# A decoder layer on one core: variances out of the last self batch, the splits ahead of GpSimd's roots, and SP as issuer of the split queries' transfers

## The chip, the cores and the metric

The program runs on one core of a Trainium2 chip. Five engines of the core work side by side, each on its own list of instructions: TensorE (PE in the rows, PEld for its weight loads), VectorE (DVE), ScalarE (ACT), GpSimd (POOL) and SyncE (SP), which here only issues transfers. They meet at semaphores: an instruction waits until a counter has reached a value, and counts another one up when it is done. The metric is the device time of one execution in microseconds; lower is better. The granted clock is the share of TensorE's full clock that the chip gave in a stretch: 1.00 is 2.4 GHz, 0.50 is 1.2 GHz.

## The reference

One decoder layer in float32 with 16 batches of 112 tokens, 256 wide: self attention, cross attention to 375 context rows of width 192, and a mixture of experts. What the change touches is the seam of the first two.

```python
x = x + self_attn(layernorm(x))          # 16 heads of 16; ends in a layernorm of its own
q = layernorm(x) @ Wq + bq               # from here: cross attention, per batch
k, v = ctx @ Wk + bk, ctx @ Wv + bv
attn = softmax(q k^T * HEAD_DIM ** -0.5)
x = x + (attn v) @ Wo + bo
x = x + experts(layernorm(x))            # top 2 of 8
```

`layernorm(x)` is `(x - mean) / sqrt(var + eps)`, so the cross attention of a batch needs that batch's row variances after self attention is through with it.

## The kernel before

Self attention goes over 16 batches, one after the other, and then cross attention does the same. `Batch(i, u)` is number `2 i + u`; `u` picks one of two buffers. Each engine has its own list, written by hand: first and last batches stand apart and the middle ones in hardware loops (`Fori`) of two batches. Nothing reorders the lists, so the order of the code is the order of work.

In a self batch VectorE makes four joins (`join`, L1325 and L1330: scores plus bias, and their maxima), ScalarE the exponentials of each (`exps`, L628), TensorE the products. Two batches late, VectorE adds the normalised result to the row `X` and takes its statistics (`row_stats`, L1230). `variances(lo, hi)` makes variances of them (L1364, one instruction a batch, and L1366), and GpSimd turns these into `rstd` by a power of -0.5 (L538, L546). The result of a self batch also goes through a root of its own, `root_res` on GpSimd (L490), which waits for VectorE's `self_res`; `self_norm` waits for it.

The first cross batch is prepared within the last self batch: `xrows` (VectorE normalises `X`), `turn_xrows` (TensorE transposes, L952), `xcopy_hsT` (ScalarE copies, L697), `proj_xq` (TensorE, L959), `take_xq` (VectorE adds the bias, L1285). The keys go by `proj_xk` (L971) and `xcopy_k` (ScalarE, L705 and L706) in two halves. Scores are made in bf16 from three parts that sum to the float32 number: GpSimd splits keys and queries into them (`split`, L511, L513, L515; `split_keys` per half, `split_queries`). The parts then go out to DRAM and come back in another layout: `k_spread` (issued by SP, L371) and `q_spread` (issued by ScalarE, L690, in `spread_queries`), read back by six transfers each as the first half of the heads' keys (L380), the queries (L385) and the other half of the keys (L388), all issued by SP. The semaphores `k_split` and `q_split` say that a split is done, `k_out` and `q_out` that the parts are in DRAM, `st_a` that the first keys and the queries are back, `st_b` the other keys. `load_context` (SP, L363) loads the context of the next batch, for `proj_xk`.

A cross batch has 16 heads. Each step `n` makes the scores of one head (`xscore`, L994), whose maximum VectorE takes (L1444), and eight heads later the scores again with the maximum in them (`xagain`, L1014; it counts `x2_done`), of which ScalarE makes exponentials (`xexp`, L678). The preparation of the next batch is spread over the steps: keys and `turn_xrows` at 0 to 2, `proj_xq` at 3, and `spread_queries` on ScalarE at 7. SP may overwrite a buffer when `x2_done` tells that the batch before last is through. Between cross batches 0 and 1 GpSimd still owes the root of self batch 15, and VectorE the last four variances.

## Time and profile before

| | |
|---|---|
| three runs without a profile | 1046.75, 1050.91, 1056.75 us; median 1050.91 |
| profiled execution | 1060.76 us, its span 1058.3 us |
| granted TensorE clock over the span | 0.915 |
| busy share of the span | TensorE 86%, its weight loads 63%, VectorE 53%, ScalarE 40%, GpSimd 36% |
| bytes moved | 99.61 MB, 94 GB/s over the span |

The rows come from the profiled execution, and times in them count from the start of its span. Self attention lies between about 55 and 304 us, cross attention between 312 and 696, the experts behind. Busy shares are averages over these three; the time of the seam, from 283 to 380 us, has to be read from that stretch alone. SPq and ACTq are the issues of transfers by SP and ScalarE.

### The profile page before, as it was taken

The numbers are of one execution on the slowest core, as the hardware profiler recorded it, in microseconds if no ns is written. First come the engines' busy times: TensorE is split into PE (matmuls) and PEld (weight loads), VectorE is DVE, ScalarE is ACT, GpSimd is POOL, SyncE is SP. The second block draws the span as 40 slices with busy tenths as digits, with TensorE's granted clock in tenths as the row PEclk, the third lists the DMA queues.
The fourth block names the chain that finished last, engine by engine and source line by source line (L and its number), as shares of the span: only waits on it lengthen the run. The fifth ranks groups of instructions, "written<-read, shape, count | busy, mean of one in ns | idle before, by whom it ended". The sixth has DMA issues, their size and how long they took to land.

```text
span 1058.3 us, 22816 instructions
## 1 busy us (share of the span) xinstructions
PE 911.5 (86%) x6890; PEld 669.2 (63%) x6891; DVE 559.6 (53%) x1776; ACT 418.2 (40%) x980; POOL 376.1 (36%) x548
## 2 busy tenths in 40 slices
PE   0789999999866999998888999863699999999996
PEld 0667777777544666666666666653567667667764
DVE  3348777778726366667767667735422222222221
ACT  1735555455512344455555455521022323323321
POOL 3743434433523222234322234010134444444442
PEclk9979999999966588999999999965599999999998
DMA  9100000000043445445566554349824444444342
GB/s 219 22 1 2 0 1 0 0 0 0 0 97 82 99 88 117 100 96 107 123 122 124 99 96 107 76 150 390 299 70 109 118 119 110 108 127 113 105 128 44
DMA packets 72289, 99.61 MB, mean 94 GB/s; under 512 B 23096, under 2 KB 59464, under 8 KB 72232
## 3 DMA queue, kind: packets, MB, share of 16 engines
q1 hardware_dynamic: 50880, 85.43, 30.5%
q0 software_dynamic: 6720, 9.18, 5.3%
q10 hardware_dynamic: 14656, 4.59, 1.7%
q8 instruction: 17, 0.28, 0.1%
q14 instruction: 16, 0.13, 0.0%
HBM read 78.67 MB, written 20.49 MB: 94 GB/s over the span
## 4 chain that ended last, share of the span: by engine, by line
PE 56%; DVE 11%; issue 10%; POOL 10%; ACT 7%; DMA 2%; ACTq 1%; SPq 1%; DVEq 1%; POOLq 1%
PE banks L1180 11%; PE banks L1199 10%; PE banks L819 4%; PE banks L981 4%; POOL big L511 3%; POOL big L513 3%; PE banks L854 3%; PE banks L971 3%; PE banks L1191 3%; ACT big L628 2%; PE banks L1026 2%; POOL big L515 2%; PE banks L1014 2%; PE banks L994 2%; PE banks L866 2%
## 5 line engine op out<-in xcount | busy, mean ns | idle before, releaser
L1444 DVE TENSOR_REDUCE big<-banks 112x1 f32<-112x375 f32 x256 | 134.8, 542 | 86.7 <-PE banks L994 86.1
L678 ACT ACTIVATE big<-banks 125x336 f32<-125x336 f32 x256 | 110.6, 453 | 86.5 <-PE banks L1014 72.6
L1180 PE MATMUL banks<-big,xT 128*128 x280 | 127.9, 600 | 1.1 <-DVE xT L1635 0.6
L1199 PE MATMUL banks<-big,work 128*128 x560 | 126.8, 379 | 0.8 <-ACT work L777 0.8
L1643 DVE TENSOR_TENSOR work<-banks,work 128x512 f32<-128x512 f32 x70 | 45.3, 686 | 142.3 <-DMA work<-in_b 132.8
L511 POOL TENSOR_TENSOR big<-big 128x375 f32<-128x375 f32 (+1 forms) x48 | 38.7, 805 | 220.5 <-ACT big L706 219.7
L1014 PEld LDWEIGHTS banks<-big,work 108*125 108x125 bf16 x768 | 86.5, 146 | 42.3 <-ACT big L678 27.2
L1199 PEld LDWEIGHTS banks<-big,work 128*128 128x128 f32 x560 | 103.7, 190 | 14.2 <-issue 1.5
L994 PE MATMUL banks<-work,big 96*112 96x375 bf16 x256 | 92.0, 360 | 22.7 <-DVE big L1444 13.0
L772 ACT ACTIVATE work<-work 128x512 f32<-128x512 f32 x70 | 43.0, 630 | 170.0 <-DVE work L1643 170.0
L1014 PE MATMUL banks<-big,work 108*125 108x112 bf16 x768 | 90.3, 229 | 20.4 <-ACT big L678 20.3
L628 ACT ACTIVATE big<-big 112x112 f32<-112x112 f32 x256 | 78.3, 377 | 66.7 <-DVE big L1330 66.7
L819 PE MATMUL banks<-big 128*128 (+1 forms) x640 | 86.5, 290 | 5.2 <-DVE big L1289 4.3
L819 PEld LDWEIGHTS banks<-big 128*128 128x128 f32 x640 | 80.6, 203 | 8.8 <-DVE big L1289 4.7
L1180 PEld LDWEIGHTS banks<-big,xT 128*128 128x128 f32 x280 | 51.1, 193 | 53.0 <-issue 53.0
L1026 PE MATMUL banks<-big 125*32 125x112 f32 x1536 | 80.3, 281 | 0.3 <-ACT big L678 0.2
L584 POOL DMA_INDIRECT out<-ys,si x35 | 56.5, 1614 | 29.1 <-POOL ys L576 29.1
L466 POOL TENSOR_TENSOR big<-big 128x224 f32<-128x224 f32 x64 | 38.5, 631 | 79.3 <-DVE big L1289 73.2
L684 ACT CAST big<-banks 12x448 bf16<-12x448 f32 x64 | 33.6, 525 | 81.0 <-PE banks L1001 80.6
L981 PE MATMUL banks<-big 96*125 96x256 f32 x192 | 61.3, 449 | 4.8 <-DVE big L1439 4.8
L994 PEld LDWEIGHTS banks<-work,big 96*112 96x112 bf16 x256 | 35.1, 137 | 46.6 <-DVE big L1444 24.8
L777 ACT COPY work<-banks 128x512 f32<-128x512 f32 x70 | 37.7, 589 | 68.0 <-PE banks L1191 68.0
(187 smaller groups left out, 1581.4 us busy)
## 6 DMA issues: line engine op xcount, KB each, us to landing
work<-in_b SPq DMA_DIRECT2D x35, 640.0 KB, 3.7
work<-k_spread SPq DMA_DIRECT2D x192, 93.8 KB, 3.4
big<-in_w SPq DMA_DIRECT2D x16, 1024.0 KB, 13.4
k_spread<-big SPq DMA_DIRECT2D x32, 281.2 KB, 3.2
big<-q_spread SPq DMA_DIRECT2D x96, 56.0 KB, 3.3
big<-in_ctxT SPq DMA_DIRECT2D x16, 281.2 KB, 3.5
q_spread<-big ACTq DMA_DIRECT2D x32, 84.0 KB, 2.7
X<-in_x SPq DMA_DIRECT2D x4, 448.0 KB, 5.6
```

The lines of the kernel that those rows point to most:

```text
L511: pool.tensor_tensor(x, x, parts[:, 0], ALU.subtract).then_inc(split_step, 1)
L584: pool.indirect_dma_start(out, bass.IndirectOffsetOnAxis(si[u][:], 0), ys[u][:], None, compute_op=ALU.add).then_inc(added[u], 16)
L628: e = act.activation(prob[k][:, a, :], score[k][:, a, :], ACT.Exp, bias=nmax[k][:, a:a + 1], scale=-1.0)
L678: act.activation(xprobT[n % 8][:], bank[2 + n % 2][0:KBS, 0:KB * S], ACT.Exp, scale=SCALE).then_inc(xexp_done, 1)
L819: m = pe.matmul(where[:, c * S:c * S + S], w[:, kk, c * P:c * P + P], hsT_all[:, kk, bass.ds(b.n * S, S)], start=(kk == 0), stop=(kk == DC ...
L981: m = pe.matmul(v_bank(kb, first), cT[b.u][:, kk, kb * KBS:kb * KBS + KBS], xw_v[:, kk, :], start=(kk == 0), stop=(kk == 1))
L994: pe.matmul(bank[j][0:S, 0:KV], qst[b.u][0:STACK, n, :], kst[b.u][0:STACK, n, :], start=True, stop=True).then_inc(xs_done, 1)
L1014: m = pe.matmul(bank[2 + n % 2][0:KBS, kb * S:kb * S + S], kst[b.u][:, n, kb * KBS:kb * KBS + KBS], qst[b.u][:, n, :], start=True, stop=True)
L1026: m = pe.matmul(bank[6][STRIP * j:STRIP * j + STRIP, a * S:a * S + S], xv[b.u][:, kb, a * HPG + j, :], xprobT[(a * HPG + j) % 8][:, kb * S ...
L1180: m = pe.matmul(bank[2 + k][:, :], xT[j.u][:, c, :], w1[:, at(e), c, k * HALF:(k + 1) * HALF].rearrange("p e f -> p (e f)"), start=(c == 0 ...
L1199: m = pe.matmul(bank[6 + j.u][:, 0:D], hidT[j.u][:, f, :], w2[:, at(e), f, :].rearrange("p e d -> p (e d)"), start=(f == 0), stop=(f == FC ...
L1444: dve.tensor_reduce(nmax_x[:, n:n + 1], bank[n % 2][0:S, 0:KV], AX.X, ALU.max, negate=True).then_inc(xmax_done, 1)
```

## The change

Four things. VectorE's `variances` for the first batches leave the last self batch; eleven instead of twelve now stand in two places between loops, six and five, for which the loop over the self batches becomes three; five remain in the first cross batch. GpSimd splits the queries of cross batch 0 ahead of the root of self batch 14, and keys and queries of cross batch 1 ahead of the root of self batch 15. In the last self batch TensorE's `turn_xrows` and `proj_xq` and ScalarE's `xcopy_hsT` stand earlier. And `q_spread` is issued by SP in `spread`, behind a wait for `q_split`, instead of by ScalarE; `load_context` moves behind the queries' loads. (The wait for `fill_set` and the `compute_val` lines move nothing: that semaphore has been set since the start of the program.)

```diff
@@ -44,7 +44,8 @@
 ROUND = 1.5 * 2.0 ** 23
 FIRST, SECOND, MIDDLE, LAST, DRAIN = range(5)
 V_STEPS = (7, 9, 13)
-EARLY = B - 4
+EARLY = B - 5
+EARLIER = 6
 HALF = FF // 2
 FH = FC // 2
 
@@ -370,10 +371,16 @@
                         sp.wait_ge(st_b[b.u], b.i * len(TERMS) * 16)
                     sp.dma_start(k_spread[b.u, :, c * P:c * P + P, :].rearrange("t p k -> p t k"), kparts[:, :, c, :]
                                  ).then_inc(k_out[c], 16)
-                if not first:
+                sp.wait_ge(q_split, b.n + 1)
+                for c in range(DC):
+                    sp.dma_start(q_spread[:, c * P:c * P + P, :].rearrange("t p s -> p t s"), qparts[:, :, c, :]
+                                 ).then_inc(q_out[c], 16)
+                if not first:
+                    if not isinstance(b.n, int):
+                        sp.compute_val((b.n + 1) * 16)
+                        sp.compute_val((b.n - 1) * H)
+                    sp.wait_ge(fill_set, 1)
                     sp.wait_ge(x2_done, (b.n - 1) * H)
-                if not last:
-                    load_context(b.next())
                 for c in range(DC):
                     sp.wait_ge(k_out[c], (b.n + 1) * 16)
                 for k, (_, kp) in enumerate(TERMS):
@@ -384,6 +391,8 @@
                 for k, (qp, _) in enumerate(TERMS):
                     sp.dma_start(qst[b.u][k * HD:(k + 1) * HD], q_spread[qp].rearrange("(d h) s -> d h s", h=H)
                                  ).then_inc(st_a[b.u], 16)
+                if not last:
+                    load_context(b.next())
                 for k, (_, kp) in enumerate(TERMS):
                     sp.dma_start(kst[b.u][k * HD:(k + 1) * HD, H // 2:],
                                  k_spread[b.u, kp].rearrange("(d h) k -> d h k", h=H)[:, H // 2:]).then_inc(st_b[b.u], 16)
@@ -425,7 +434,7 @@
         @block.gpsimd
         def _(pool):
             def root(k):
-                pool.wait_ge(s_ve, k + 1)
+                pool.wait_ge(s_ve, k)
                 pool.tensor_tensor(rstd[:], ve[:], neghalf[:], ALU.pow).then_inc(s_rstd, 1)
 
             pool.memset(fill[:], 0.0).then_inc(fill_set, 1)
@@ -441,7 +450,7 @@
                 pool.memset(vm[u][:, :, HD:HD + 1], 1.0).then_inc(consts, 1)
                 pool.memset(xv[u][:, :, :, HD:HD + 1], 1.0).then_inc(consts, 1)
             pool.wait_ge(consts, 13)
-            root(0)
+            root(1)
 
             pool.wait_ge(c_in, 5 * 16)
             with pool.Fori(0, B // 2) as i:
@@ -534,20 +543,22 @@
                 split_queries(b)
                 add_xbo(b)
 
-            pool.wait_ge(s_ve, 2)
+            pool.wait_ge(s_ve, 3)
             pool.tensor_tensor(rstd[:, 0:EARLY], ve[:, 0:EARLY], neghalf[:, 0:EARLY], ALU.pow).then_inc(s_rstd, 1)
             split_keys(Batch(0, 0), True)
+            split_queries(Batch(0, 0))
             root_res(Batch(B // 2 - 1, 0))
-            split_queries(Batch(0, 0))
             add_xbo(Batch(0, 0))
+            split_keys(Batch(0, 1), False)
+            split_queries(Batch(0, 1))
             root_res(Batch(B // 2 - 1, 1))
-            split_batch(Batch(0, 1))
-            pool.wait_ge(s_ve, 3)
+            add_xbo(Batch(0, 1))
+            pool.wait_ge(s_ve, 4)
             pool.tensor_tensor(rstd[:, EARLY:B], ve[:, EARLY:B], neghalf[:, EARLY:B], ALU.pow).then_inc(s_rstd, 1)
             with pool.Fori(1, B // 2) as i:
                 for u in range(2):
                     split_batch(Batch(i, u))
-            root(3)
+            root(5)
 
             def held(count):
 
@@ -661,14 +672,13 @@
                 if last:
                     xcopy_k(x0, 1, True)
                 copy_pT(b, 1)
-                exps(b, 3)
                 if last:
                     xcopy_hsT(x0, True)
+                exps(b, 3)
                 copy_pT(b, 2)
                 copy_pT(b, 3)
                 if last:
                     copy_oT(b)
-                    spread_queries(x0)
 
 
 
@@ -683,12 +693,6 @@
                 act.wait_ge(m_turned, b.n * NHG + a + 1)
                 act.copy(qst[b.u][STACK:FULL, a * HPG:(a + 1) * HPG, :],
                          max_bank().unsqueeze(1).broadcast_to([MROWS, HPG, S])).then_inc(m_ready, 1)
-
-            def spread_queries(b):
-                act.wait_ge(q_split, b.n + 1)
-                for c in range(DC):
-                    act.dma_start(q_spread[:, c * P:c * P + P, :].rearrange("t p s -> p t s"), qparts[:, :, c, :]
-                                  ).then_inc(q_out[c], 16)
 
             def xcopy_hsT(b, first=False):
                 act.wait_ge(x_hs_turned[b.u], b.i + 1)
@@ -731,8 +735,6 @@
                             xcopy_hsT(b.next())
                         if n == 3:
                             xcopy_k(b.next(), 1, False)
-                        if n == 7:
-                            spread_queries(b.next())
                     if place != FIRST:
                         if n == 12:
                             xcopy_oT(b.prev())
@@ -922,20 +924,20 @@
                 scores(b, 3)
                 if not first:
                     turn_att(b.prev())
+                if last:
+                    pe.wait_ge(xk_ready[0], DC)
+                    turn_xrows(x0, None)
                 turn_probs(b, 1)
                 if not last:
                     proj_v(b.next())
                 else:
-                    pe.wait_ge(xk_ready[0], DC)
-                    turn_xrows(x0, None)
+                    proj_xq(x0)
                 weigh(b, 1)
                 if not first:
                     proj_o(b.prev())
                 turn_probs(b, 2)
                 if not last:
                     proj_vs(b.next())
-                else:
-                    proj_xq(x0)
                 weigh(b, 2)
                 turn_probs(b, 3)
                 if last:
@@ -1382,8 +1384,6 @@
             def self_batch(b, first, last, norm):
                 x0 = Batch(0, 0)
                 join(b, 0)
-                if last:
-                    variances(0, EARLY)
                 join(b, 1)
                 if not last:
                     take_qe(b.next(), False)
@@ -1509,9 +1509,12 @@
             self_batch(Batch(0, 0), True, False, False)
             self_batch(Batch(0, 1), False, False, False)
             self_batch(Batch(1, 0), False, False, True)
-            with dve.Fori(1, B // 2 - 1) as i:
-                self_batch(Batch(i, 1), False, False, True)
-                self_batch(Batch(i + 1, 0), False, False, True)
+            for lo, hi, seen in ((1, 4, 0), (4, 6, EARLIER), (6, 7, EARLY)):
+                if seen:
+                    variances(0 if seen == EARLIER else EARLIER, seen)
+                with dve.Fori(lo, hi) as i:
+                    self_batch(Batch(i, 1), False, False, True)
+                    self_batch(Batch(i + 1, 0), False, False, True)
             self_batch(Batch(B // 2 - 1, 1), False, True, True)
             take_xv(b0, 0, True)
             take_xv(b0, 1, True)
```

GpSimd's list from the end of the self loop to the first cross loop, before and after. L490 (now L499) is the root of a self batch, L511 to L515 (now L520 to L524) are a split, 128x375 of keys and 128x224 of queries:

```order
L538 TENSOR_TENSOR rstd<-ve,neghalf 112x12 [waits s_ve]
...
L511 TENSOR_TENSOR big<-big 128x375 [waits xk_ready0]
L513 TENSOR_TENSOR big<-big,ones 128x375 [waits split_step]
L515 TENSOR_TENSOR big<-big 128x375 [waits split_step]
L490 TENSOR_TENSOR rstd<-ve,neghalf 112x1 [waits ln_ve]
L511 TENSOR_TENSOR big<-big 128x224 [waits xq_ready0]
...
L530 TENSOR_TENSOR X<-X,big 112x256 [waits x_hs]
L490 TENSOR_TENSOR rstd<-ve,neghalf 112x1 [waits ln_ve]
L511 TENSOR_TENSOR big<-big 128x375 [waits k_out0,xk_ready1]
```

```order
L547 TENSOR_TENSOR rstd<-ve,neghalf 112x11 [waits s_ve]
...
L520 TENSOR_TENSOR big<-big 128x224 [waits xq_ready0]
L522 TENSOR_TENSOR big<-big,ones 128x224 [waits split_step]
L524 TENSOR_TENSOR big<-big 128x224 [waits split_step]
L499 TENSOR_TENSOR rstd<-ve,neghalf 112x1 [waits ln_ve]
L539 TENSOR_TENSOR X<-X,big 112x256 [waits x_hs]
L520 TENSOR_TENSOR big<-big 128x375 [waits k_out0,xk_ready1]
...
L524 TENSOR_TENSOR big<-big 128x224 [waits split_step]
L499 TENSOR_TENSOR rstd<-ve,neghalf 112x1 [waits ln_ve]
```

Each root, which waits for `ln_ve`, now stands behind the query split that it stood ahead of, and the second one behind a whole batch's splits.

SP's list for the first two cross batches, before and after:

```order
L371 DMA k_spread<-big 128x3x375 x2
L363 DMA big<-in_ctxT 96x2x375
L380 DMA work<-k_spread 16x3000 x6
L385 DMA big<-q_spread 16x1792 x6
L388 DMA work<-k_spread 16x3000 x6
```

```order
L372 DMA k_spread<-big 128x3x375 x2
L376 DMA q_spread<-big 128x3x112 x2
L387 DMA work<-k_spread 16x3000 x6
L392 DMA big<-q_spread 16x1792 x6
L364 DMA big<-in_ctxT 96x2x375
L397 DMA work<-k_spread 16x3000 x6
```

Two issues come in ahead of the key loads, and the context falls behind the query loads.

ScalarE's list at steps 5 to 9 of the first cross batch, before and after:

```order
L647 COPY big<-banks 128x224 [waits o_done,att_turned]
L684 CAST big<-banks 12x448 [waits m_turned]
L690 DMA q_spread<-big 128x3x112 [waits q_split]
L690 DMA q_spread<-big 128x3x112
L678 ACTIVATE big<-banks 125x336 [waits xpv_done0,x2_done]
```

```order
L658 COPY big<-banks 128x224 [waits o_done,att_turned]
L694 CAST big<-banks 12x448 [waits m_turned]
L688 ACTIVATE big<-banks 125x336 [waits xpv_done0,x2_done]
L688 ACTIVATE big<-banks 125x336 [waits x2_done]
L694 CAST big<-banks 12x448 [waits m_turned]
```

The wait for `q_split` and the two issues are gone from the place ahead of the first exponential.

## Rows read from the trace of the kernel before

**Rows 1.** Busy time by stretch: from:to, length; the engines' busy; granted clock, DMA share, GB/s.
```profile
286.90:300.60 13.70, 11.91 (x52) 7.65 (x52) 6.31 (x25) 6.34 (x18) 5.12 (x6) 0.50 0.19 54
...
344.90:371.00 26.10, 25.89 (x153) 17.19 (x153) 10.14 (x26) 9.79 (x22) 7.59 (x10) 0.50 0.44 99
378.30:674.40 296.10, 265.36 (x2654) 188.76 (x2653) 200.93 (x547) 150.44 (x351) 98.27 (x130) 0.97 0.53 111
```

**Rows 2.** TensorE in time order: start, length, instruction, [idle before, releaser].
```profile
288.06 2.87 PE L971 MATMUL banks<-big 96*128 96x375 f32 x4 [2.03 <-ACT big L706]
...
296.27 2.05 PE L897 MATMUL banks<-big 128*112 128x256 f32 x4
...
312.60 0.53 PE L994 MATMUL banks<-work,big 96*112 96x375 bf16 x1 [8.06 <-DMA big<-q_spread]
...
329.90 0.37 PE L994 MATMUL banks<-work,big 96*112 96x375 bf16 x1 [1.17 <-DVE big L1444]
336.46 0.57 PE L1014 MATMUL banks<-big,work 108*125 108x112 bf16 x3 [6.19 <-ACT big L678]
```

**Rows 3.** The chain of waits, at the second cross batch: start, length, what.
```profile
341.76 3.06 DMA big<-q_spread
```

**Rows 4.** GpSimd in time order, from the last self batch on.
```profile
302.88 0.54 POOL L490 TENSOR_TENSOR rstd<-ve,neghalf 112x1 f32<-112x1 f32 x1 [4.97 <-DVE ve L1359]
...
304.72 0.61 POOL L515 TENSOR_TENSOR big<-big 128x224 bf16<-128x224 f32 x1
...
326.84 0.55 POOL L490 TENSOR_TENSOR rstd<-ve,neghalf 112x1 f32<-112x1 f32 x1 [20.84 <-DVE ve L1359]
...
334.30 0.61 POOL L515 TENSOR_TENSOR big<-big 128x224 bf16<-128x224 f32 x1
```

**Rows 5.** ScalarE in time order, over the same stretch.
```profile
285.87 1.22 ACT L628 ACTIVATE big<-big 112x112 f32<-112x112 f32 x4 [0.92 <-DVE big L1330]
...
322.42 0.57 ACT L706 ACTIVATE big<-banks,big 128x375 f32<-128x375 f32 x1
...
335.96 0.79 ACT L678 ACTIVATE big<-banks 125x336 f32<-125x336 f32 x2 [10.69 <-issue]
```

**Rows 6.** Issues of transfers by ScalarE and SP in a middle cross batch.
```profile
504.72 0.92 ACTq L690 DMA_DIRECT2D q_spread<-big  x2
...
503.47 0.38 SPq L363 DMA_DIRECT2D big<-in_ctxT  x1
506.07 2.65 SPq L380 DMA_DIRECT2D work<-k_spread  x6
509.19 2.64 SPq L385 DMA_DIRECT2D big<-q_spread  x6
```

**Rows 7.** TensorE's waits from 378.3 to 674.4 us: total, times, longest.
```profile
PE banks L1014 <- ACT big L678: 13.9, 13, 1.1
```

**Rows 8.** VectorE in time order, in the last self batches.
```profile
267.14 0.62 DVE L1325 TENSOR_TENSOR big<-banks,big 112x448 f32<-112x448 f32 x1 [1.30 <-PE banks L854]
...
283.19 0.90 DVE L1364 BATCH_NORM_AGGREGATE mv<-stat 112x2 f32<-112x6 f32 x12
...
300.78 0.69 DVE L1285 TENSOR_TENSOR big<-banks,big 128x224 bf16<-128x224 f32 x2 [5.86 <-PE banks L959]
```

**Rows 9.** SP's issues for the first cross batch.
```profile
301.20 2.65 SPq L380 DMA_DIRECT2D work<-k_spread  x6
308.00 2.63 SPq L385 DMA_DIRECT2D big<-q_spread  x6
```

**Rows 10.** TensorE at the start of two cross batches in the middle.
```profile
493.83 0.36 PE L994 MATMUL banks<-work,big 96*112 96x375 bf16 x1
...
494.25 1.53 PE L971 MATMUL banks<-big 96*128 96x375 f32 x4
...
516.02 0.32 PE L994 MATMUL banks<-work,big 96*112 96x375 bf16 x1
```

**Rows 11.** Transfers by issue: engine, count, size of each, median us to landing.
```profile
big<-in_ctxT SPq DMA_DIRECT2D x16, 281.2 KB, 3.5
```

## Prediction

> **What bounds the kernel now.** I read the granted clock by stretch first, then the chain of waits over the handover from self to cross attention, then the engines around it, then one cross batch from the middle. TensorE is the bound: in the cross batches between 378.3 and 674.4 us it is busy 265.36 of 296.10 us, and the clock is 0.97 there, near the upper level (2.4 GHz) [rows 1]. Around the handover it is another picture. From 286.9 to 300.6 us and again from 344.9 to 371 the clock is 0.50 (1.2 GHz) while TensorE is busy 25.89 of 26.10 us in the second [rows 1]: the same matmuls at twice the time. What went before is idling. TensorE waits 2.03 us for ScalarE's copy of the first key half (ends 288.06), 8.06 us for the first batch's queries to land (ends 312.60), 6.19 us for an exponential (ends 336.46) [rows 2], and the second batch's first scores come with the landing at 341.76 + 3.06 = 344.8 us [rows 3].
>
> Who is late? Queries: GpSimd has them ready to split, but its next instruction is a root that waits 4.97 us for VectorE's variance of self batch 14; only then come the splits, which end at 305.33 [rows 4]. For the second batch the root of self batch 15 blocks it for 20.84 us; the splits end at 334.91 [rows 4]. ScalarE stands behind that: it is to issue the split queries' transfers, and its next exponential starts at 335.96 after 10.69 us [rows 5]. That is TensorE's 6.19 us. In the middle of the cross stage the same seat costs less but every time: the two issues take 0.92 us at 504.72 [rows 6], and TensorE waits for ScalarE's exponential 13 times, 13.9 us in all, 1.07 each [rows 7].
>
> **The change, part by part.** The sum runs against the profiled execution, 1060.76 us (span 1058.3).
>
> *Variances.* Twelve aggregates leave the last self batch: 0.90 us plus the add, some 1.0 us between two joins at 283.19 [rows 8]. ScalarE's exponentials waited 0.92 us for the later join [rows 5], and the key copy for which TensorE waited 2.03 us stands behind them; so TensorE goes on about 1.0 us sooner, at 287.1. Eleven aggregates now stand between loops, where VectorE idles 1.30 us for TensorE before each join [rows 8]; six cost 0.45 us and an add, so nothing. Without that cover, or if starting the two new loops costs more than the idle, it is 0 to 1 us twice; I take 0. GpSimd's root has 11 columns instead of 12 and waits for nothing.
>
> *Queries first.* They were ready at 300.78 + 0.69 = 301.47 us [rows 8]. 1.0 us falls away with the variances, and TensorE's 2.05 us projection [rows 2] now comes behind the query projection, against which ScalarE's copies move ahead one after the other (about 0.7 us, an estimate; its last exponentials start 0.3 us later for it, with the whole wait for the landing as cover): ready at about 299.2. The root is no longer in front: the split (303.42 to 305.33, 1.9 us [rows 4]) ends at 301.1, 4.2 us sooner.
>
> *SP's list.* A new wait for the split stands on SP, and behind it are all its loads. Two issues (0.92 us by [rows 6]) end at 302.0. Six key loads, which were issued from 301.20 while nobody waited, now stand between: 2.65 us, to 304.7; six query loads, 2.63 us, to 307.3 [rows 9]. The last is issued at 306.9 and lands 2.4 us later (308.00 + 2.63 to 312.60, less one issue) to 3.06 us [rows 3], at 309.3 to 310.0. I take 309.8: the first cross batch starts 2.8 us sooner, not 4.2, for SP's issuing is late next.
>
> *Second batch.* Its second key half is copied at 322.99 [rows 5], now 320.2. GpSimd needs 7.5 us for two key splits and a query split (327.39 to 334.91 [rows 4]), so 2.8 for a key half; the last key split ends at 323.0, the queries at 324.9, and only then the root of batch 15, which VectorE wants some 17 us into the batch. SP: 324.9 + 0.92 + 2.65 + 2.63, then 3.06 less one issue, is 333.7. TensorE itself: 309.8 + 17.3 us to the head that starts at 329.90 [rows 2], and six of sixteen heads at the later pace of 22.19 us a batch [rows 10], 8.3 us: 335.4. TensorE is the later one, and ScalarE's wait is gone. Against 344.8 that is 9.4 us sooner, all told. The second batch took 33.5 us (to 378.3) at the lower level. Here is the largest unknown: what clock it gets when the 6.19 us of idling are gone. The bounds are 22.2 (full level) and 33.5 us; I take 23.7, near the first: 22.19 and 1.5 us for one short stretch at the lower level (an estimate from the 7.6 us that all such stretches of the later batches cost, below). Third batch: 335.4 + 23.7 = 359.1, so 19.2 us sooner.
>
> *Thirteen later batches.* ScalarE loses the two issues: the gap of 13.9 us has no more cause. SP takes them over while it waits for the keys to land: the split ends at 504.72, so SP is through at 505.64 and its key loads began at 506.07 [rows 6]. Nothing is pushed. What is moved past is the context of the next batch: issued at 503.47 before, now behind the last query load at 511.4 (509.19 + 2.64, less one issue of 0.4) [rows 6]. It lands 3.5 us later by the median [rows 11], 514.9; TensorE wants it 0.42 us into the batch, which then starts at 516.02 - 1.07 = 514.95 [rows 10]. So it is nearly even, to a few tenths: I take 0.1 us a batch, 12.6 us net, with 0 and 13.9 as bounds. Then the stretches at the lower level: 296.1 - 13 x 22.19 = 7.6 us over the full pace [rows 1, 10]. Each follows some idling, most of it this gap; I take 5 us back. That is 17.6 us.
>
> For the moved issues one rule speaks against the change. The Trainium skill, DMA: Bandwidth & Descriptors, section Rules for kernel authors, says that spreading transfers over several issuing engines brings no bandwidth, since all use the same 16 DMA engines, and saves only the sequencer's issue time. By it the move gives that saving up: SP's list grows by 0.92 us a batch, a loss of up to 13 x 0.92 = 12 us if SP's list were the bound, where the rows above give a gain of 12.6.
>
> **Sum.** 19.2 + 17.6 = 36.8 us: 1060.76 - 36.8 = 1024.0. The profiled execution lies 9.85 us over the median of 1050.91 and above all three runs, so runs without a profile may have less of the lower level to win back. If the offset stays whole, it is 1014.1; if what is won includes it, 1024.0. I say 1019.
>
> **Rivals.** *The clock stays low in the second batch.* For: 25.89 of 26.10 us busy did not raise it [rows 1], and idling of 5 us or more before the first batch remains, as do VectorE's waits (1.17 us before 329.90 [rows 2]). Against: the 6.19 us went right before that stretch. Then the 33.5 us stay: 1019 + 9.8 = 1029, and up to 1035 if the third batch starts low too. It gets 0.22, since the row just named shows a busy TensorE that did not get the clock back. The Trainium skill, TensorE: Matmul & The Clock Gate, section What's actually happening, holds that activity releases the throttle; by it this rival would get next to no chance, and that row does not agree.
>
> *The gap moves.* Context or queries land later than TensorE is ready, and the 1.07 us reappear as a wait at each batch's start. For: the margin computed above is under half a microsecond. Against: the queries no longer share the queue with a context ahead of them. It gives back 12.6 us, with the 5 us of clock 17.6: 1032 to 1037. 0.13.
>
> *Slower.* The same wait, larger: the context goes behind twelve loads on one queue. It decides at a landing of 4.0 us (514.95 + 0.42 less the issue at 511.4). To lose the 32 us won, each of 14 batches would have to wait 2.3 us, a landing of over 6 us, and idling of 2.03 us was followed by the lower level for 13.7 us [rows 1, 2]: then 1055 to 1070. The 3.5 us speak against it. 0.05.
>
> *More.* If the 2.03 us, now about 1.0, no longer bring the clock down at 287 us, the queries come some 4 us earlier still (an estimate: the 13.7 us at the lower level are 6.8 at the upper, and a part of them is ScalarE's); with the whole offset, about 1008. 0.08.
>
> **How the numbers follow.** Forecast 0.52, the rest as given. 1019 is the forecast. The range of 1004 to 1037 leaves out the slower rival, the far ends of the first two, and a little below. A measurement of this kernel tells about 1% from no change, 10.5 us. Faster by more needs under 1040.4: forecast, more, clock, and nearly all of the moved gap, 0.89; within 1%, 0.06; slower, 0.05.
>
> **What would show it.** Right: no instruction of ScalarE waits near 335 us; GpSimd's second root comes behind the splits; the first cross scores start near 310, the second batch near 335, the third near 359; the 13 waits on ScalarE gone; periods near 21.2 us. Wrong: a clock of 0.50 after 335 us, a DMA as releaser of the first matmuls of a cross batch or of the key projection behind them, or a self stage longer than before.

## The result, and the profile after

The changed kernel takes 1040.51 us (median of 15 executions, 1029.63 to 1048.65) against 1050.42 us (15, 1046.18 to 1056.94) beside it. The ratio counts undisturbed executions alone, those no more than 1.5% above the fastest beside them: it is 0.989 (interval 0.986 to 0.992, fourteen executions), and beside later experiments it was 0.982 (0.976 to 0.987, two of four; the profile of 1043.74 us, the second in the table below, is of one left out) and 0.978 (0.974 to 0.982, five of six). It is faster by 1 to 2%, where 3% was forecast, and the first figure lies above the range. The profiled execution took 1038.0 us, span 1036.0, granted clock 0.926.

Stretches of the changed kernel, in the columns of [rows 1]: the handover, the first cross batch, the second, the thirteen behind, the rest.

```profile
288.00:303.00 15.00, 11.65 (x51) 7.15 (x51) 6.92 (x27) 5.94 (x17) 6.72 (x10) 0.54 0.11 38
311.80:338.90 27.10, 24.19 (x112) 16.43 (x112) 18.70 (x55) 7.71 (x17) 9.25 (x12) 0.63 0.50 119
338.90:373.00 34.10, 33.59 (x209) 22.78 (x206) 14.69 (x45) 12.16 (x28) 7.60 (x10) 0.53 0.32 76
373.00:652.00 279.00, 257.46 (x2653) 184.96 (x2652) 201.03 (x547) 148.86 (x351) 98.29 (x130) 0.99 0.52 117
652.00:1036.00 384.00, 337.54 (x1636) 242.03 (x1634) 119.19 (x274) 100.13 (x183) 130.42 (x176) 0.90 0.47 138
```

The thirteen later batches take 279.0 us for 296.1. The second still takes 34.1 us at a clock of 0.53, as it took 33.4 (344.9 to 378.3) in the profile of before. TensorE in time order, as [rows 2]:

```profile
289.18 2.77 PE L973 MATMUL banks<-big 96*128 96x375 f32 x4 [1.11 <-ACT big L710]
...
298.44 2.05 PE L961 MATMUL banks<-hsT,big 128*128 128x112 f32 x8 [0.87 <-ACT hsT L701]
...
311.80 0.53 PE L996 MATMUL banks<-work,big 96*112 96x375 bf16 x1 [2.50 <-DMA big<-q_spread]
...
327.12 0.56 PE L996 MATMUL banks<-work,big 96*112 96x375 bf16 x1 [0.68 <-DVE big L1444]
```

The waits of 2.03 and 8.06 us have become 1.11 and 2.50; the one of 6.19 us for ScalarE is gone. Yet from 326.9 us on TensorE is at the lower level again, among waits for VectorE of 0.30, 0.54 and 0.68 us:

```profile
326.90:371.20 44.30, 42.79 (x250) 29.04 (x251) 22.30 (x68) 15.24 (x35) 9.90 (x13) 0.50 0.43 103
```

The profile of before has a stretch of the same length at that level. It begins inside the 6.19 us wait, which starts at 330.3:

```profile
331.30:375.70 44.40, 38.65 (x230) 26.09 (x230) 20.21 (x58) 14.96 (x33) 12.63 (x17) 0.50 0.52 114
```

GpSimd and SP, as [rows 4, 9]: the second splits end and the root stands behind them, with no wait; the six key loads stand between the split queries' issues and the query loads.

```profile
326.20 0.61 POOL L524 TENSOR_TENSOR big<-big 128x224 bf16<-128x224 f32 x1
326.77 0.56 POOL L499 TENSOR_TENSOR rstd<-ve,neghalf 112x1 f32<-112x1 f32 x1
```
```profile
303.25 0.90 SPq L376 DMA_DIRECT2D q_spread<-big  x2
304.26 2.75 SPq L387 DMA_DIRECT2D work<-k_spread  x6
307.12 2.68 SPq L392 DMA_DIRECT2D big<-q_spread  x6
309.83 0.42 SPq L364 DMA_DIRECT2D big<-in_ctxT  x1
```

TensorE's waits from 373 to 652 us, as [rows 7], and the context's landing, as [rows 11]:

```profile
PE banks L996 <- DVE big L1444: 9.5, 26, 0.6
PE banks L983 <- DVE big L1439: 4.6, 13, 0.4
PE banks L973 <- DMA big<-in_ctxT: 3.4, 6, 1.0
PE banks L996 <- DMA big<-q_spread: 0.7, 1, 0.7
```
```profile
big<-in_ctxT SPq DMA_DIRECT2D x16, 281.2 KB, 3.8
```

The thirteen waits for ScalarE are gone; six short ones for the context and one for the queries stand in their place, and two kinds for VectorE, which the second profile of before shows too (below).

### The profile page after: what moved, and what is told of

Read it like the earlier page. It is cut to its first block, busy times and chain, and to the rows that moved or that the text cites. A ratio compares the mean times of both kernels' runs of the same rounds, so it can differ in the third digit from the quotient of the medians.

```text
span 1036.0 us, 22789 instructions
## 1 busy us (share of the span) xinstructions
PE 907.7 (88%) x6890; PEld 668.0 (64%) x6891; DVE 559.7 (54%) x1777; ACT 416.9 (40%) x980; POOL 375.3 (36%) x548
## 4 chain that ended last, share of the span: by engine, by line
PE 57%; DVE 14%; issue 8%; ACT 6%; DMA 5%; POOL 5%; SPq 4%; DVEq 1%; POOLq 0%; ACTq 0%
PE banks L1182 11%; PE banks L1201 10%; PE banks L821 4%; PE banks L973 4%; PE banks L983 3%; PE banks L856 3%; PE banks L1193 3%; ACT big L639 2%; DMA big<-in_ctxT 2%; PE banks L996 2%; PE banks L1028 2%; DVE big L1444 2%; PE banks L1016 2%; SPq L387 2%; DVE big L1332 2%
## 5 line engine op out<-in xcount | busy, mean ns | idle before, releaser
L520 POOL TENSOR_TENSOR big<-big 128x375 f32<-128x375 f32 (+1 forms) x48 | 38.5, 802 | 218.2 <-ACT big L710 215.1
L821 PEld LDWEIGHTS banks<-big 128*128 128x128 f32 x640 | 80.7, 204 | 10.3 <-DVE big L1291 6.2
## 6 DMA issues: line engine op xcount, KB each, us to landing
big<-in_w SPq DMA_DIRECT2D x16, 1024.0 KB, 13.2
```

The source lines that it names most:

```text
L821: m = pe.matmul(where[:, c * S:c * S + S], w[:, kk, c * P:c * P + P], hsT_all[:, kk, bass.ds(b.n * S, S)], start=(kk == 0), stop=(kk == DC ...
```

## The experiments

*Theory A*: the later batches gain what the change frees, and what the handover could gain is lost because TensorE, after its idling there, runs the second cross batch at the lower level. The rivals are in each expectation. In the table, "first" is the first product of the cross stage, counted from VectorE's first reciprocal of the self stage (84.55 us in the profile of before, 86.84 in that of after), since the preparation ahead of it varies by some 4 us between executions; then the spans of the first, second and thirteen later batches with the second's granted clock. The median is that of all n executions.

```
kernel                        first  1st   2nd  clock  13 later  median us (n)   ratio
before, profile shown         228.1  32.3  33.4  0.54   296.1    1050.42 (15)
before, 2nd and 3rd profile   228.1  32.8  27.1  0.75   289.0
                              227.1  31.5  27.5  0.75   298.6
changed, profile shown        225.0  27.1  34.1  0.53   279.0    1040.51 (15)    0.989
changed, 2nd and 3rd          224.5  27.5  34.2  0.52   283.6    1038.66 (4)     0.982
                              221.6  26.8  27.1  0.74   282.7    1030.57 (6)     0.978
SP issues only                229.1  31.4  27.3  0.74   282.7    1042.73 (12)    0.993
order only, two profiles      224.2  26.4  27.6  0.74   288.9    1042.22 (12)    0.993
                              225.7  27.5  34.4  0.52   293.6
context first, two profiles   223.9  26.4  28.2  0.74   279.6    1035.55 (6)     0.989
                              225.2  27.5  34.3  0.52   281.3
context first, two batches    224.1  26.5  23.3  0.89   288.7    1035.79 (4)     0.989
queries halved to ScalarE     226.8  27.6  34.4  0.52   283.6    1043.58 (1)
filled: both places           221.9  24.6  26.7  0.76   282.3    1026.14 (6)     0.979
filled: handover, twice       221.9  24.6  23.3  0.89   281.4    1023.14 (4)     0.978
                              221.9  24.9  27.4  0.73   283.2    1023.91 (6)     0.972
filled: self batch alone      222.0  26.5  27.5  0.73   280.5    1029.64 (4)     0.980
filled: first cross batch     222.2  27.1  34.4  0.52   277.2    1030.86 (4)     0.983
filled both, context first    224.3  23.4  22.3  1.00   277.3    1025.91 (4)     0.980
before, filled                226.3  28.5  27.5  0.73   293.2    1044.42 (10)    0.995
```

**The two halves of the change.** First the old order with SP issuing the split queries and the context behind them:

```diff
...
-                        if n == 7:
-                            spread_queries(b.next())
...
```


> The kernel before with one part of the change alone: SP issues the split queries' transfers and the context load goes behind the query loads; variances, GpSimd's order and TensorE's order are as before. Theory A (the change is worth what it takes out of the middle of the cross stage, and the seam's gain is eaten by the lower clock level in the second cross batch): most of the gain is here, 8 to 11 us of the 12 that the whole change measures, 1039 to 1042 us, ratio 0.990 to 0.993; ScalarE's 13 waits gone, the second batch still starting at a landing of the queries near 344 us. Rival B (the gap only moved to the context's landing, so the middle of the cross stage gives nothing, and the measured gain is the seam's): no difference, 1048 to 1052 us.

0.993 (0.990 to 0.996): the ratio lies at the edge of A's figure, but the gain is 6.6 us between the medians where 8 to 11 were expected. The thirteen waits for ScalarE are gone, and 6.6 us in eight waits for the context have come. Then everything but that, ScalarE still issuing:

> The whole change but for its SP part: ScalarE issues the split queries' transfers as in the kernel before and SP's list is the one of before; variances, GpSimd's order and TensorE's order are changed. Theory A: the first two cross batches start some 5 us sooner, the second still runs at the lower level, and the 1.07 us gaps stay: 1044 to 1049 us, ratio 0.994 to 0.999. Rival B: the whole gain, 1037 to 1041 us.

0.993 (0.990 to 0.995): more than expected, and a miss for A, by which the handover's gain is nearly all lost. Its second batch had a clock of 0.74, and TensorE's waits from 362 to 650.9 us are still ScalarE's:

```profile
334.40:362.00 27.60, 26.28 (x209) 18.01 (x206) 15.09 (x45) 11.72 (x28) 7.62 (x10) 0.74 0.37 91
```
```profile
PE banks L1017 <- ACT big L681: 13.9, 13, 1.1
...
```

So both halves gain, each some 0.7%; together they would make 1.5%, which lies among the 1.1, 1.8 and 2.2% measured for the whole.

**The context's place.** Changed kernel, context's load back ahead of the key loads:

```diff
+                if not last:
+                    load_context(b.next())
                 for c in range(DC):
                     sp.wait_ge(k_out[c], (b.n + 1) * 16)
```


> The whole change, with the context load back at its place ahead of the key loads. Theory A: TensorE's 3.4 us of waits for the context in the thirteen later batches go, and the queries land 0.5 us later, so 1 to 3 us off the changed kernel, 1037 to 1039 us. Rival B: 10 us or more off it, under 1031 us.

0.989 (0.985 to 0.992), the ratio that the changed kernel had beside its own run of before (the median, 1035.55 us, lies under the 1037 to 1039 expected). TensorE's waits from 363 to 642.6 us show why there is no more in it:

```profile
...
PE banks L996 <- DMA big<-q_spread: 4.1, 6, 1.5
```

The waits for the context (3.4 us, six, beside 0.7 us for the queries) turn into as many for the queries (4.1 us): the sum of the two stays, whichever goes first.

**Filling TensorE's idle time.** Matmuls of 64 columns whose results nobody reads, to a PSUM bank that is free at that time, in the last self batch, in the last wait (448 columns), and ahead of five heads of the first cross batch:

```diff
+                    pe.wait_ge(s_read[1], 2 * B - 1)
+                    busy(3, P, 8)
                     proj_xk(x0, 1, True)
...
+            busy(4, STACK, 6, 448)
             over_batches_and_drain(pe, cross_batch)
...
+                    if place == FIRST:
+                        busy(4, STACK, {6: 2, 7: 4, 9: 5, 11: 1, 12: 4}.get(n, 0))
```


> The whole change, with matmuls added whose results nobody reads, in TensorE's waits of the last self batch (8, 10 and 6 of them), between self and cross (6 of 448 columns) and ahead of steps 6, 7, 9, 11 and 12 of the first cross batch. They add work and take none away. Theory A: the idling of the seam is what brings the lower level in the second cross batch; with it filled the 44 us stretch at 0.50 and the two of 13.7 us ahead of it are gone, 12 to 20 us off the changed kernel, 1021 to 1029 us. Rival C (the lower level there does not depend on the idling that the added matmuls fill): no gain, 1039 to 1045 us, the stretch at 0.50 as long as before.

1026.14 us, 0.979 (0.974 to 0.983): inside A's figure, though the second batch, which A has at the upper level, still took 26.7 us at 0.76. Each place alone:

> The changed kernel with idle-filling matmuls only in the last self batch and the handover (to a PSUM bank that nothing reads), none inside the first cross batch. Theory A (idling at the handover puts TensorE on the lower level, and the second batch's stretch follows from it): both 13.7 us stretches ahead of the first cross batch go and the second batch's stretch shrinks to under 25 us; ratio to the kernel before 0.975 to 0.985, nearly that of the filling in both places (0.979). Rival B (the sub-microsecond waits on VectorE inside the first cross batch set the stretch in the second): the handover speeds up by about 3 us but a stretch of 30 to 45 us stays in the second batch; ratio 0.984 to 0.990.

> The changed kernel with idle-filling matmuls only ahead of steps 6, 7, 9, 11 and 12 of the first cross batch, none at the handover. Theory A: the stretches of 13.7 us at the handover stay and the second batch's stretch stays at 30 to 45 us; ratio 0.987 to 0.992, as the changed kernel. Rival B: the handover stays as it was, but the second batch's stretch falls to under 25 us; ratio 0.975 to 0.983.

The handover: 0.978 (0.972 to 0.983), an interval that overlaps with the unfilled kernel's beside it (0.976 to 0.987). The first cross batch: 0.983 (0.978 to 0.987), with a second batch of 34.4 us at 0.52, as A has it; the ratio lies under A's figure, but so does the unfilled kernel's beside it, 0.982. No gain shows. The handover and both cross batches of the former, then its time up to and behind the next fall:

```profile
288.00:303.00 15.00, 13.76 (x115) 10.51 (x115) 6.00 (x21) 5.05 (x13) 6.44 (x9) 1.00 0.37 96
305.70:330.30 24.60, 20.75 (x111) 14.21 (x111) 19.22 (x55) 7.59 (x17) 9.29 (x12) 0.75 0.58 130
330.30:353.60 23.30, 21.81 (x208) 15.25 (x205) 15.30 (x45) 11.50 (x28) 7.56 (x10) 0.89 0.39 96
283.00:318.10 35.10, 30.48 (x203) 21.23 (x199) 19.80 (x67) 12.69 (x34) 17.04 (x21) 1.00 0.36 89
318.10:335.20 17.10, 15.62 (x82) 10.40 (x82) 11.24 (x38) 5.81 (x13) 2.43 (x3) 0.50 0.56 116
```

After 35 us at the upper level TensorE falls in the first cross batch, among waits for VectorE of 1.01, 0.54 and 0.69 us: idling at the handover is not needed for a fall there. At 1.00 instead of 0.54 in the handover, the queries are ready sooner, and the first product comes 3.1 us earlier (221.9 for 225.0). But the unfilled kernel's third profile, in which the lower level began only at 293.0 us (207.8 after the reciprocal, against 202.5 in the profile shown), has it at 221.6:

```profile
288.00:293.00 5.00, 3.52 (x28) 1.95 (x26) 4.65 (x20) 2.58 (x8) 3.04 (x4) 1.00 0.17 58
293.00:303.00 10.00, 7.99 (x46) 5.44 (x47) 2.00 (x8) 3.34 (x9) 4.71 (x8) 0.50 0.37 95
```

The filling makes the early product regular, and no earlier than some unfilled executions have it. Now without the filling in the last wait:

> The changed kernel with filling in the last self batch alone, none in the wait for the queries' landing. If the small waits of the last self batch start the run of stretches: as with filling in the whole handover, both 13.7 us stretches gone, ratio 0.975 to 0.983. If the wait for the queries (2.3 to 4.6 us in the profiles, lengthened as TensorE arrives sooner) is enough by itself: a stretch of 10 to 14 us from that wait on and 20 to 45 us in the second batch, ratio 0.983 to 0.989.

0.980 (0.972 to 0.988), 222.0 us to the first product: the filling of the last self batch is enough for that. TensorE still fell, 2.8 us ahead of the wait for the queries (3.48 us, from 303.1), and stayed at the lower level through it:

```profile
300.30:303.10 2.80, 2.80 (x8) 1.70 (x6) 0.00 (x0) 0.25 (x1) 0.00 (x0) 0.51 0.85 206
303.10:306.60 3.50, 0.05 (x1) 0.00 (x1) 0.76 (x2) 0.00 (x0) 0.00 (x0) 0.50 0.53 129
```

The first batch had 0.76, and the second took 27.5 us. So the ratio is that of the first alternative, the lengths at the lower level (13.7 us around the wait, 20.4 in the second batch) are those of the second, and the wait did not start the fall: neither is borne out whole. Filling with the context first:

> The changed kernel with the next context's load back ahead of the key loads and the filling in both places. If the two effects add, the quiet batches lie 20.9 to 21.5 us apart without the half-microsecond waits on the context, and the handover runs at the full level: 1018 to 1028 us, ratio 0.970 to 0.980, at best 0.5% under the filling alone (0.979). If the context's place is worth nothing: 0.977 to 0.981.

0.980 (0.975 to 0.986), which does not tell the two alternatives apart. Its profile is the one with a second batch wholly at the upper level, and the shortest of all spans, 1014.5 us; two other executions took 1024.04 and 1027.79 us, so that is possible and not certain.

```profile
332.60:354.90 22.30, 19.93 (x212) 14.02 (x204) 16.09 (x47) 11.97 (x29) 7.58 (x10) 1.00 0.51 118
```

**Was the profile of before an ordinary one?** The forecast was made from one execution with a clock of 0.915. Both kernels again, unaltered:

> The changed kernel once more, unaltered, beside the others on this chip. If the second batch's stretch varies from execution to execution, this profile shows it at another length than 44.4 us (17 to 40 us) and a span shorter by about half the difference; if it belongs to the program, it is 44 us again. Ratio 0.986 to 0.992 either way.

> The kernel before, unaltered, for a second profile. The executions of it without a profile show a median granted clock near 0.933, against 0.915 in the profiled one from which the forecast was made. If that execution had stretches at the lower level that the usual one has not, this profile shows a clock of 0.925 to 0.938, a second cross batch with under 30 us at the lower level instead of 44.4 and fewer short ones behind it, and a span of 1044 to 1050 us; the changed kernel's loss is then that it has in nearly every execution what the kernel before has in few. If not: 0.91 to 0.92 again, near 1058 us.

> The same once more, for the spread between executions: clock 0.925 to 0.938 and a span of 1044 to 1050 us if the profile behind the forecast was an exception, 0.91 to 0.92 and near 1058 us if not.

The first of before:

```profile
347.30:374.40 27.10, 25.88 (x205) 17.89 (x206) 14.50 (x41) 11.65 (x27) 7.61 (x10) 0.75 0.44 100
374.40:663.40 289.00, 257.77 (x2653) 183.57 (x2652) 200.82 (x547) 150.11 (x351) 98.22 (x130) 1.00 0.54 114
```
```profile
PE banks L1014 <- ACT big L678: 13.9, 13, 1.1
PE banks L994 <- DVE big L1444: 9.5, 26, 0.6
PE banks L981 <- DVE big L1439: 4.8, 13, 0.6
```

It took 1048.55 us at a clock of 0.937: the second batch 27.1 us, and thirteen later ones at 22.2 us each, with the same waits as in [rows 7] but none of the short falls to the lower level. The other (1055.47 us, 0.927, span over the 1050 expected) has the 27.5 us and some of the falls. So the order of before can run its second batch in 27 us, as two of its three profiles do. The changed kernel's second profile showed 34.2 us, as the first; its ratio, 0.982, is lower than expected.

**The clock's price without the change.** The kernel before, filled in its last self batch and in the 8 us wait:

> The kernel before, its order untouched, with idle-filling matmuls in its last self batch and in its 8 us wait at the handover. Theory A (the clock is a cost of its own at the handover, not of the new order): the stretches there and most of the second batch's go, 10 to 16 us gained, ratio 0.985 to 0.990, at a granted clock of 0.94 to 0.95. If filling only pays with the new order: 0.993 to 1.000.

0.995 (0.993 to 0.998), 5.5 us between the medians, less than A's 10 to 16: a miss; the ratio lies in the range of the other alternative, with an interval that leaves out 1. The handover ran without a fall, but the second batch still had 0.73. The wait of 6.19 us for ScalarE inside the first batch [rows 2] had not been filled.

**Does SP's issuing end last?** In the changed kernel ScalarE issues three of the six query loads for the first cross batch.

```diff
+                    for k, (qp, _) in enumerate(TERMS):
+                        if k >= 3:
+                            act.dma_start(qst[0][k * HD:(k + 1) * HD], ...)
```


> The changed kernel with three of the six query loads of the first cross batch issued by ScalarE, idle there, instead of SyncE. If SyncE's issuing is what ends last ahead of the first cross batch, as forecast: the first product starts 1.0 to 1.4 us sooner than in the changed kernel (225.0 us from the start of the self stage), at 223.6 to 224.0. If the landing of the split queries or TensorE's clock ends last: 224.6 to 225.2.

226.8 us: later than either figure. SP and the landing, from the chain of waits:

```profile
303.41 1.76 SPq L387
...
307.99 4.11 DMA big<-q_spread
```

The changed kernel's, in the same view:

```profile
309.37 2.29 DMA big<-q_spread
```

One key load took 1.76 us to issue instead of 0.42, ahead of ScalarE's first issue, so SP's last query load went out no sooner behind the split's end than before (301.90 to 307.99, 303.24 to 309.37: 6.1 us in both), and it took 4.11 us to land instead of 2.29. Whether SP's issuing ends last was not settled by it; the landing can take back what issuing wins.

**Rule or chance in the second batch?** Two more profiles, and the context ahead in the first two batches only:

> The changed kernel with the next context's load ahead of the key loads in the first two cross batches alone. If the context behind the query loads is what lengthens the second batch's stretch at the lower level: that stretch falls to 20 to 30 us, the batch takes 27 to 29 us instead of 34, and the ratio is 0.3 to 0.7% under the changed kernel's, 0.979 to 0.985. If it is chance or the order alone: 34 us again, ratio 0.983 to 0.989.

> The changed kernel with the context's load ahead of the key loads in every batch, a second profile. If its shorter second batch was no chance: 26 to 30 us between the first products of the second and third batch again, against 34. If chance: 34.

> The changed order with ScalarE still issuing the split queries, a second profile. If its shorter second batch was no chance: 26 to 30 us again, and the later batches 22.2 us apart. If chance: 34.

23.3 us at 0.89 with the context ahead in two batches, but 34.3 and 34.4 us where the same kernels had shown 28.2 and 27.6: it varies from execution to execution of one kernel, and the context's place does not decide it. At last the filled and the unfilled kernel on one chip:

> The changed kernel with filling in the last self batch and the handover, once more with more executions. If the lower level at the handover and in the second batch is what the forecast missed: ratio 0.974 to 0.982, at least 0.5% below the unfilled kernel beside it, median 1020 to 1028 us, clock 0.940 to 0.948. If the first figure was luck: within 0.3% of the unfilled kernel.

> The changed kernel, unaltered, beside it: ratio 0.985 to 0.992, clock 0.920 to 0.930, and in its profile a second cross batch of 34 us as in the three profiles of this order so far, or 27 to 28 if that too varies.

1023.91 against 1030.57 us, 0.972 (0.968 to 0.976) and 0.978 (0.974 to 0.982), both below the range expected; the unfilled kernel's second batch took 27.1 us this time:

```profile
333.70:360.80 27.10, 25.86 (x209) 17.94 (x206) 15.06 (x45) 11.62 (x28) 7.62 (x10) 0.74 0.34 79
```

The filled kernel beats the unfilled by 0.6% and the kernel before by 2 to 3%. In this pair of profiles the second batches are alike (27.4 and 27.1 us), and what the filling wins shows in the first, 24.9 us for 26.8. Of Theory A this is left: in all profiles but one the second batch runs at the lower level for a part or the whole of it, which costs up to 12 us (34.4 for 22.3). That idling at the handover is the cause is not shown: with the handover filled, falls still came.

## Why the prediction was wrong, by its steps

*First cross batch: right, with some luck in the execution.* TensorE's wait for the key copy shrank from 2.03 to 1.11 us (1.0 forecast to go). The splits end 4.4 us sooner (303.24 - 86.84 against 305.33 - 84.55), where 4.2 was forecast. The first product was to be 2.8 us sooner; it came at 311.80 in an execution whose self stage began 2.3 us later, so 3.1 us sooner. In the two other profiles of the changed kernel it came 3.6 and 6.4 us sooner, the last with the upper level held past 287 us, which is the condition of the rival *More*. In the chain of waits SP's issues follow each other from 303.25 us to the last query load's landing, as the prediction has it; that fewer of them would let the batch start sooner was not shown by the run made for it.

*Second batch's start: nearly.* The root no longer blocks the splits, ScalarE's 10.7 us wait and TensorE's 6.19 us are gone. Counted from the reciprocal, it came 8.3 us sooner where 9.4 was forecast. The first batch took 27.1 us where 25.6 was forecast; TensorE fell to the lower level at 326.9 already, which the sum did not have.

*Second batch at 23.7 us: the step that failed.* The argument was that the 6.19 us of idling bring the clock down, so without them it holds. They go, and it falls all the same, among waits of 0.7 us and less; the stretch at the lower level is as long as before, 44.3 us for 44.4. The rival "the clock stays low in the second batch" came true: 34.1 us, 10.4 more than the term. Of the nine profiles without filling that have the new order, five show 34 us and three 27 to 28; one alone is near 23.7. The Trainium skill, TensorE: Matmul & The Clock Gate, section What's actually happening, says that a kernel's start at the lower rate lasts longer in some runs than in others, and that this ramp costs under 1% of a typical span. A fall in mid-kernel varied here too: the changed kernel's at this place lasted 44.3 us in one execution (326.9 to 371.2) and 27.3 in another (320.3 to 347.6). The figure is that of a start, and is not to be carried over: against the 22.3 us of the one batch at the upper level, the second batch alone lost 34.1 - 22.3 = 11.8 us, 1.1% of 1036.

*Later batches: right in the mechanism, and in the sum partly by luck.* 17.0 us measured (296.09 less 279.07), 17.6 forecast; ScalarE's 13.9 us are gone and 4.1 us of waits on transfers have come where 1.3 was allowed, so *The gap moves* came true in a small part. But the three profiles of before have 296.1, 289.0 and 298.6 us there, and those of the changed kernel 279.0, 283.6 and 282.7: 12.8 us between the means. How much an execution has of the short falls moves it: the clock there was 0.97, 1.00 and 0.96 in the profiles of before.

*The basis.* 1060.76 us was an exception: the 77 other executions of before in this study lie between 1045.77 and 1058.18, median 1050.01. Taken from before's second profile (1048.55 us), the changed kernel's gains are 3.1 us to the first batch, 5.7 more in it, minus 7.0 in the second (34.1 for 27.1), 10.0 in the later thirteen: 11.8, less 1.0 in the rest and 0.4 in the preparation, 10.4 us of span, and the medians differ by 9.9. The prediction saw that the profile lay above every run, and still counted half of that as won on top (1019 for 1024.0); none of it was. The 22.8 us between the two profiled times are 9.9 at the medians because the one lay 10.3 us above its own and the other 2.5 below. Of the 21.5 us between 1019 and the median, 10.4 are then the second batch's term, 1.2 its start, 0.6 the later batches, 2.3 a later start of the self stage, less 0.4 outside the span; 5.0 are the half of the offset, and 2.5 what the median lies above the profiled execution.

Where the rest stays open: what decides between 23, 27 and 34 us in the second batch. No long one shows in five profiles with the handover filled, and six show in ten of the new order without that (the nine above and the one filled in the first cross batch), which is too few to rule out chance; stretches of 17 to 27 us at the lower level remained in four of those five.

## What to carry to other kernels

A profile whose time lies outside the range of its kernel's other runs is a poor basis for what a stretch is worth: look at its clock against theirs, and take the part by which it is above them out of the sum first. Removing the longest wait ahead of a stretch at the lower clock need not bring the clock back: here the fall came all the same, among waits of 0.68 us and less, though it is not shown that these cause it. Thirty matmuls that nobody reads, placed in TensorE's waits at the handover, gave 0.6%. Where two transfers share a gap, putting one behind the other may only change the name of the wait, as it did here.

## What was not expected of the hardware

With TensorE busy 42.79 of 44.30 us the granted clock stayed at 0.50 for all of it, and in another execution of the same program the second batch ran at 0.74. In all profiles the batch's time goes with that clock: 22.3 us at 1.00, 23.3 at 0.89, 26.7 to 28.2 at 0.73 to 0.76, 33.4 to 34.4 at 0.52 to 0.54.
